# A plain write instead of an accumulating one for the first expert into each accumulator

## The chip, the cores and the metric

The kernel runs on one core of a Trainium2 chip. Its time is the device time of one launch in microseconds; of the kernel before there are three timed runs, with the median as its time. A profiled execution of the same kernel stands beside them, and every start time and duration of an instruction below comes from that one.

## The reference

The input `x` has 4 x 512 = 2048 tokens of 128 features. Three blocks follow each other, each added to the residual stream:

```python
x = x + 0.5 * ffn(layernorm(x))
x = x + attn(layernorm(x))
x = x + 0.5 * ffn(layernorm(x))       # the same weights again
```

`ffn` is a layer of 8 experts in which each expert picks its 256 tokens:

```python
xn = x * rsqrt(mean(x * x) + eps) * norm_weight
probs = softmax(xn @ router_w.T + router_b)              # [2048, 8]
gates, idx = top_k(probs.T, 256)                         # each expert's 256 tokens
ye = gelu(xn[idx] @ fc1.T + b1) @ fc2.T + b2             # [8, 256, 128]
out = zeros.at[idx].add(ye * gates)                      # a token may be picked by several experts, or by none
gate_sums = zeros.at[idx].add(gates)
return out / max(gate_sums, 1e-9)
```

Within one expert no token occurs twice. `attn` is a scan: nine doubling steps, each two small matrix products around a sine and cosine, with a norm by the row's maximum, and a projection at the end. It matters here only as what stands between the two expert layers. All is in float32.

## The kernel before, in words

The work runs as one program with five instruction streams (TensorE, VectorE, ScalarE, GpSimd, and SyncE for the plain DMAs), written out in order by hand; semaphores alone tie them together. `ffn_pe`, `ffn_act`, `ffn_dve` and the loop over `k` on GpSimd are the expert layer, run for k = 0 and k = 1 with the attention block between.

An expert layer has these stages. The tokens are normalised and routed; every token's row with its 8 probabilities (136 floats) is written to DRAM (`rows_dram`). The top 256 of each expert are found by a search over the bits of the probabilities, and VectorE writes the tokens of each expert's slots to `token_i`, 128 slots to a column, so two columns for each expert (L793).

Then the expert stage. GpSimd issues all its gathers first: `gather(f, k, e)` for experts 0 to 7, two indirect DMAs each (L434), each of which fetches 128 rows of `rows_dram` to `taken`. TensorE transposes them (L1032), VectorE scales them (L804), TensorE multiplies by fc1 (L1041), ScalarE applies the gelu (L543), TensorE multiplies by fc2 (L1055), VectorE adds the bias (L812) and multiplies by the gates into `y_gated` (L816). `y_gated` has four buffers, so from expert 4 on VectorE waits until the scatters of four experts earlier have landed.

After its sixteenth gather GpSimd issues the scatters, `scatter(f, k, e)` for experts 0 to 7, two indirect DMAs each (L446). There are two accumulators in DRAM for each layer, `acc_dram[k][0]` for even experts and `acc_dram[k][1]` for odd ones, 2048 rows of 512 bytes each. All four are filled with zeros near the start of the program, by four direct DMAs (L425). A scatter reads 128 rows of `y_gated` and adds each to the row of the accumulator that its index names. Ahead of an expert's two scatters GpSimd waits for two semaphores:

- `acc0` or `acc1`: the zeros and all earlier scatters into the same accumulator have landed (`acc_done(e // 2)`);
- `y`: the expert's output is ready.

When all even experts' scatters have landed, SyncE reads back the first two batches of `acc_dram[k][0]`, and when all odd ones have, the rest (L368). VectorE multiplies the sums by half the inverse gate sums and adds them to the residual (L833); for the last two batches GpSimd adds the two accumulators first (L463). The next block starts from there, or, in the second layer, the output is written.

Of the kernel before, what the change touches and what calls it, by code (L numbers as in the profile page):

```python
# [46 lines left out]
ALU = mybir.AluOpType  # L47
# [58 lines left out]
def build(nc, x, attn_w, attn_b, freq_w, freq_b, out_w, out_b, proj_w, proj_b, identity,  # L106
          norm_w, router_wt, router_b, blob, fc2_b, const_f, const_i, out):
    ctx = ExitStack()
    with ctx:
        def sb(name, shape, dt=F32):  # L110
            return ctx.enter_context(nc.sbuf_tensor(name, shape, dt))
# [82 lines left out]
        y_gated = sb("y_gated", [P, 4, CT, C])  # L194
# [122 lines left out]
        def acc_done(experts):  # L317

            return 16 + 16 * CT * experts
# [70 lines left out]
        def attention_setup(chain):  # L390

            g = nc.gpsimd
            chain.eng.wait_ge(s_const, 16 * 5)
            chain.eng.wait_ge(s_wts, 16 * 11)

            g.tensor_copy(q[:, :, 0:PAD], ident_col[:, :].rearrange("p (a b) -> p a b", a=1)
                          .to_broadcast([P, BATCHES, PAD])).then_inc(s_attn_setup, 1)

            g.tensor_scalar(freq_sb[:, :, :], freq_in[:, :, :], PER_TURN, None, ALU.mult).then_inc(s_attn_setup, 1)
            g.tensor_scalar(freq_col[:, :], freq_col[:, :], PER_TURN, None, ALU.mult).then_inc(s_attn_setup, 1)  # L400

            rest = rows3[:, :, :].rearrange("p a c -> p (a c)")
            for n in range(3):
                chain.link(g.tensor_copy(parts3[:, n, :], rest))
                if n < 2:
                    chain.link(g.tensor_tensor(rest3[:, n, :], rest, parts3[:, n, :], ALU.subtract))
                    rest = rest3[:, n, :]
            third = const("third")
            for n in range(3):
                chain.link(g.tensor_scalar(pick3[:, n, :], parts3[:, n, :], third[:, n:n + 1], None, ALU.mult))  # L410
            chain.link(g.tensor_tensor(pick3[:, 0, :], pick3[:, 0, :], pick3[:, 1, :], ALU.add))
            g.tensor_tensor(bias3[:, :, :].rearrange("p a c -> p (a c)"), pick3[:, 0, :], pick3[:, 2, :], ALU.add)\
                .then_inc(s_attn_setup, 1)

        @block.gpsimd
        def _(pool):
            chain = Chain(pool, s_pool)
            nc.gpsimd.memset(ones3[:, :], 1.0).then_inc(s_setup, 1)
            nc.gpsimd.memset(acc_sb[:, 0, :, :], 0.0).then_inc(s_zeros, 1)

            pool.wait_ge(s_zeros, 1)
            pool.wait_ge(s_const, 16 * 5)
            for k in range(2):
                for par in range(2):
                    pool.dma_start(acc_dram[k][par].rearrange("(p t) c -> p (t c)", p=P),  # L425
                                   acc_sb[:, 0, :, :].rearrange("p t c -> p (t c)")).then_inc(ffn[k][f"acc{par}"], 16)
            attention_setup(chain)

            def gather(f, k, e):

                pool.wait_ge(f["token"], e // 2 + 1)
                for c in range(CT):
                    n = e * CT + c
                    nc.gpsimd.indirect_dma_start(  # L434
                        out=taken[:, e, c, :], out_offset=None, in_=rows_dram[k],
                        in_offset=bass.IndirectOffsetOnAxis(ap=token_i[:, n:n + 1], axis=0))\
                      .then_inc(f[f"taken{e}"], 16)

            def scatter(f, k, e):

                pool.wait_ge(f[f"acc{e % 2}"], acc_done(e // 2))

                pool.wait_ge(f["y"], e + 1)
                for c in range(CT):
                    n = e * CT + c
                    nc.gpsimd.indirect_dma_start(  # L446
                        out=acc_dram[k][e % 2], out_offset=bass.IndirectOffsetOnAxis(ap=token_i[:, n:n + 1], axis=0),
                        in_=y_gated[:, e % 4, c, :], in_offset=None, compute_op=ALU.add).then_inc(f[f"acc{e % 2}"], 16)

            for k in range(2):  # L450
                f = ffn[k]
                pool.wait_ge(f["rows"], 16 * 2)

                for e in range(EXPERTS):
                    gather(f, k, e)
                for e in range(EXPERTS):
                    scatter(f, k, e)

                for b in (2, 3):
                    tiles = slice(b * TPB, (b + 1) * TPB)  # L460
                    pool.wait_ge(f[f"back0_{b}"], 16)
                    pool.wait_ge(f[f"back1_{b}"], 16)
                    nc.gpsimd.tensor_tensor(acc_sb[:, 1, tiles, :], acc_sb[:, 0, tiles, :], acc_sb[:, 1, tiles, :],  # L463
                                            ALU.add).then_inc(f["summed"], 1)
# [753 lines left out]
```

## Time and profile before

| | |
|---|---|
| time, median of 3 runs | 360.43 us (359.63 to 360.61) |
| the profiled execution's own time | 358.79 us |
| its span | 357.0 us |
| TensorE busy | 224.7 us (63% of the span) |
| VectorE busy | 215.4 us (60%) |
| ScalarE busy | 163.7 us (46%) |
| GpSimd busy | 98.6 us (28%) |
| GpSimd's share of the chain that ended last | 19% |
| DMA packets, all queues | 26663 |
| of these the software queue | 6208 |

The span is what lies between the first and the last recorded event of the profiled execution; its own time has a little around it. Start times are in microseconds from the span's start. An engine's busy share says how much it works, the chain that ended last says when the end waited for it: the chain is followed back from the last instruction, at each step to what released it or to the instruction before it on its engine. "Issue" in these views is idle time in which the engine waited for nothing that the profile shows. The profile's POOL is GpSimd, DVE is VectorE, ACT is ScalarE, PE is TensorE. The granted clock of TensorE is 1.00 at 2.4 GHz and 0.50 at 1.2 GHz.

### The profile page before, as it was taken

To read this page: it belongs to the slowest core of one execution; us is meant where nothing else is said; L and a number is where in the kernel's file an instruction comes from. 1 tells how busy PE (TensorE), PEld (TensorE's weight loads), DVE (VectorE), ACT (ScalarE), POOL (GpSimd) and SP (SyncE) were. 2 spreads that over 40 slices of the span, in tenths; PEclk is the share of its full clock that TensorE was granted. 3 is DMA by queue.
4 is the path that set the end of the run, shared out by engine and by line. 5 is a ranking of instruction groups with operands and counts; after the bars stand their busy time and mean duration, and the time that the engine had idled before them with its cause. 6 is when DMAs were issued, how large, how long until landed. Compare 5 with 4: busy or idle time off the path is not lost.

```text
span 357.0 us, 5471 instructions
## 1 busy us (share of the span) xinstructions
PE 224.7 (63%) x1760; PEld 172.1 (48%) x1760; DVE 215.4 (60%) x786; ACT 163.7 (46%) x367; POOL 98.6 (28%) x91
## 2 busy tenths in 40 slices
PE   0960033999400789999999999986820219997000
PEld 0860032899300436666666666655710207997000
DVE  5747774234217917888888888899457761333053
ACT  2644412444200487887778887724544133342000
POOL 2245006778852000000000000000000047788802
PEclk9999999999855599999999999996555556999555
DMA  6999201234456000000000000000210002244484
GB/s 188 360 310 400 87 3 39 57 45 37 38 88 176 1 2 0 2 2 2 2 0 2 2 2 0 2 3 0 76 50 0 1 23 57 47 39 37 36 221 141
DMA packets 26663, 22.97 MB, mean 64 GB/s; under 512 B 3088, under 2 KB 24336, under 8 KB 26128
## 3 DMA queue, kind: packets, MB, share of 16 engines
q1 hardware_dynamic: 20432, 14.14, 12.8%
q0 software_dynamic: 6208, 8.52, 12.4%
q8 instruction: 14, 0.23, 0.3%
q14 instruction: 9, 0.07, 0.1%
HBM read 13.09 MB, written 9.57 MB: 63 GB/s over the span
## 4 chain that ended last, share of the span: by engine, by line
PE 37%; POOL 19%; DVE 18%; issue 11%; ACT 7%; DMA 5%; SPq 0%; DVEq 0%; POOLq 0%
POOL acc L446 11%; POOL taken L434 8%; PE quad L1089 6%; PE bank L1145 5%; PE quad L1128 5%; PE pair L1128 5%; ACT signs L519 4%; PE quad L1092 4%; PE pair L971 3%; PE bank L961 2%; DMA acc<-y_gated,token_i 2%; DMA acc_sb<-acc 2%; DVE stats L624 2%; DVE xres L833 2%; PE pair L1113 2%
## 5 line engine op out<-in xcount | busy, mean ns | idle before, releaser
L434 POOL DMA_INDIRECT taken<-rows,token_i x32 | 30.6, 957 | 205.9 <-DVE token_i L793 196.7
L446 POOL DMA_INDIRECT acc<-y_gated,token_i x32 | 50.0, 1562 | 9.8 <-issue 9.8
L543 ACT ACTIVATE hidden<-quad,weights 128x256 f32<-128x256 f32 x64 | 26.8, 470 | 42.9 <-PE quad L1041 42.6
L1041 PE MATMUL quad<-taken_t,weights 128*128 128x256 f32 x128 | 35.2, 424 | 1.6 <-DVE taken_t L804 1.6
L961 PE MATMUL bank<-cf,normed 128*128 128x128 f32 x48 | 11.0, 400 | 39.4 <-DVE normed L655 39.3
L833 DVE SCALAR_TENSOR_TENSOR xres<-acc_sb,gate_sum,xres 128x128 f32<-128x128 f32 x48 | 14.5, 367 | 29.1 <-DMA acc_sb<-acc 26.6
L1055 PEld LDWEIGHTS pair<-weights,hidden 128*128 128x128 f32 x256 | 30.8, 192 | 0.7
L1055 PE MATMUL pair<-weights,hidden 128*128 128x128 f32 x256 | 30.8, 275 | 0.0
L812 DVE TENSOR_TENSOR y_sum<-pair,fc_bias 128x256 f32<-128x256 f32 x16 | 6.8, 424 | 38.2 <-PE pair L1055 38.2
L1041 PEld LDWEIGHTS quad<-taken_t,weights 128*128 128x128 f32 x128 | 26.0, 214 | 6.7 <-DVE taken_t L804 3.2
L474 ACT ACTIVATE normed<-xres,shift_by,newton 128x128 f32<-128x128 f32 x24 | 9.9, 482 | 40.7 <-DVE shift_by L648 40.7
L961 PEld LDWEIGHTS bank<-cf,normed 128*128 128x128 f32 x48 | 8.4, 205 | 41.2 <-DVE normed L655 31.4
L883 DVE SCALAR_TENSOR_TENSOR frac<-turns,phase 128x256 f32<-128x256 f32 x36 | 15.3, 425 | 17.6 <-ACT turns L559 17.2
L556 ACT ACTIVATE phase<-quad,freq_col 128x256 f32<-128x256 f32 x36 | 17.0, 473 | 17.7 <-PE quad L1092 17.7
L519 ACT ACTIVATE signs<-quad,cand_neg 128x1024 bf16<-128x1024 f32 x14 | 15.6, 1113 | 19.0 <-DVE cand_neg L708 15.9
L1000 PE MATMUL bank<-enough,same_bf 128*128 128x1 bf16 x14 | 2.6, 184 | 34.2 <-DVE enough L720 34.2
L1145 PE MATMUL bank<-cf,q_tok 128*128 128x128 f32 x144 | 23.6, 287 | 0.0
L1089 PE MATMUL quad<-q,freq_sb 128*64 128x256 f32 x144 | 23.5, 404 | 0.0
L587 ACT ACTIVATE q<-bank 128x512 f32<-128x512 f32 x36 | 20.9, 580 | 4.3 <-PE bank L1145 4.3
L1092 PE MATMUL quad<-q,freq_sb 128*64 128x256 f32 x144 | 21.7, 379 | 0.0
L1128 PE MATMUL quad<-out_w_sb,waves 64*128 64x128 f32 x288 | 20.9, 285 | 1.0 <-ACT waves L594 1.0
L1128 PEld LDWEIGHTS quad<-out_w_sb,waves 64*128 64x128 f32 x288 | 17.5, 187 | 8.0 <-ACT waves L594 8.0
(153 smaller groups left out, 475.8 us busy)
## 6 DMA issues: line engine op xcount, KB each, us to landing
weights<-in_blob SPq DMA_DIRECT2D x8, 514.0 KB, 8.6
acc<-acc_sb POOLq DMA_DIRECT2D x4, 1024.0 KB, 8.1
acc_sb<-acc SPq DMA_DIRECT2D x16, 256.0 KB, 3.9
rows<-normed SPq DMA_DIRECT2D x4, 544.0 KB, 3.9
xres<-in_x SPq DMA_DIRECT2D x4, 256.0 KB, 3.6
out<-xres SPq DMA_DIRECT2D x4, 256.0 KB, 3.1
fc_bias<-in_fc_b SPq DMA_DIRECT2D x1, 512.0 KB, 6.0
taken<-rows,token_i POOLq DMA_INDIRECT x32, 2.6
```

The lines of the kernel that those rows point to most:

```text
L434: nc.gpsimd.indirect_dma_start(out=taken[:, e, c, :], out_offset=None, in_=rows_dram[k], in_offset=bass.IndirectOffsetOnAxis(ap=token_i[:, ...
L446: nc.gpsimd.indirect_dma_start(out=acc_dram[k][e % 2], out_offset=bass.IndirectOffsetOnAxis(ap=token_i[:, n:n + 1], axis=0), in_=y_gated[: ...
L519: chain.link(nc.scalar.activation(signs[:, :], quad[:, :, :].rearrange("p a b -> p (a b)")[:, own_tiles * P:TOKENS], ACT.Sign, bias=cand_n ...
L543: ins = nc.scalar.activation(hidden[:, e % 2, ft, :], quad[:, 2 * (e % 2) + half, t * CAP:(t + 1) * CAP], ACT.Gelu, bias=weights[:, e, FF ...
L833: ins = nc.vector.scalar_tensor_tensor(xres[:, g, :], acc_sb[:, par, g, :], gate_sum[:, g:g + 1], xres[:, g, :], ALU.mult, ALU.add)
L961: ins = nc.tensor.transpose(bank[b % 2][:, t * P:(t + 1) * P], normed[:, b * TPB + t, 0:C], ident)
L1041: ins = nc.tensor.matmul(quad[:, 2 * (e % 2) + ft // 2, (ft % 2) * CAP:(ft % 2 + 1) * CAP], weights[:, e, ft * P:(ft + 1) * P], taken_t[:, ...
L1055: ins = nc.tensor.matmul(bank[2 + e % 2][:, c * P:(c + 1) * P], hidden[:, e % 2, ft, c * P:(c + 1) * P], weights[:, e, FF + ft * C:FF + (f ...
L1089: nc.tensor.matmul(quad[half * NF:(half + 1) * NF, b % 2, 0:HALF], freq_sb[:, 1, :], q[:, b, PAD + half * HALF:PAD + (half + 1) * HALF], s ...
L1092: ins = nc.tensor.matmul(quad[half * NF:(half + 1) * NF, b % 2, 0:HALF], freq_sb[:, 0, :], q[:, b, PAD + half * HALF - shift:PAD + (half + ...
L1128: nc.tensor.matmul(z_ps[:, half, t * P:(t + 1) * P], waves[rows, b % 2, wave, t * P:(t + 1) * P], out_w_sb[rows, wave, :], start=t == 0 an ...
L1145: ins = nc.tensor.transpose(bank[b % 2][:, t * P:(t + 1) * P], q_tok[:, b % 2, t, :], ident)
```

## The change

In both expert layers the scatters of experts 0 and 1, the first into the even and the first into the odd accumulator, are no longer accumulating DMAs but plain ones: they write the 128 rows where the accumulating ones add them to rows of zeros. The scatters of experts 2 to 7 still add. The zeros are still written, since rows that neither expert picks have to hold them, and every wait stays. The order of the instructions is the same on every engine; the lines behind L448 have numbers that are one higher.

```diff
             def scatter(f, k, e):
                 pool.wait_ge(f[f"acc{e % 2}"], acc_done(e // 2))
                 pool.wait_ge(f["y"], e + 1)
                 for c in range(CT):
                     n = e * CT + c
                     nc.gpsimd.indirect_dma_start(
                         out=acc_dram[k][e % 2], out_offset=bass.IndirectOffsetOnAxis(ap=token_i[:, n:n + 1], axis=0),
-                        in_=y_gated[:, e % 4, c, :], in_offset=None, compute_op=ALU.add).then_inc(f[f"acc{e % 2}"], 16)
+                        in_=y_gated[:, e % 4, c, :], in_offset=None,
+                        compute_op=ALU.bypass if e < 2 else ALU.add).then_inc(f[f"acc{e % 2}"], 16)
```

## Rows read from the trace of the kernel before

**Rows 1.** The page's chain that ended last: shares of the span by line.
```profile
POOL acc L446 11%; POOL taken L434 8%; PE quad L1089 6%; PE bank L1145 5%; PE quad L1128 5%; PE pair L1128 5%; ACT signs L519 4%; PE quad L1092 4%; PE pair L971 3%; PE bank L961 2%; DMA acc<-y_gated,token_i 2%; DMA acc_sb<-acc 2%; DVE stats L624 2%; DVE xres L833 2%; PE pair L1113 2%
```

**Rows 2.** GpSimd's groups: count, busy us, mean ns of one, idle before, releaser.
```profile
L446 POOL DMA_INDIRECT acc<-y_gated,token_i x32 | 50.0, 1562 | 9.8 <-issue 9.8
L434 POOL DMA_INDIRECT taken<-rows,token_i x32 | 30.6, 957 | 205.9 <-DVE token_i L793 196.7 <-issue 9.1
...
L425 POOL DMA_DIRECT2D acc<-acc_sb x4 | 2.4, 602 | 6.3 <-DMA router_bias<-in_router_b 6.3
```

**Rows 3.** GpSimd in order of time, first expert stage: start us, us, instruction, idle before.
```profile
73.42 0.94 POOL L434 DMA_INDIRECT taken<-rows,token_i  x1 [0.30 <-issue]
74.67 1.63 POOL L446 DMA_INDIRECT acc<-y_gated,token_i  x1 [0.30 <-issue]
76.60 1.56 POOL L446 DMA_INDIRECT acc<-y_gated,token_i  x1 [0.31 <-issue]
...
82.17 1.55 POOL L446 DMA_INDIRECT acc<-y_gated,token_i  x1 [0.30 <-issue]
...
85.88 1.55 POOL L446 DMA_INDIRECT acc<-y_gated,token_i  x1 [0.31 <-issue]
...
102.61 1.55 POOL L446 DMA_INDIRECT acc<-y_gated,token_i  x1 [0.30 <-issue]
```

**Rows 4.** VectorE in order of time: the outputs of experts 2 and 3.
```profile
76.88 0.48 DVE L816 TENSOR_SCALAR y_gated<-y_sum,taken 128x128 f32<-128x128 f32 x2
...
80.61 0.80 DVE L816 TENSOR_SCALAR y_gated<-y_sum,taken 128x128 f32<-128x128 f32 x2
```

**Rows 5.** DMA queues from 78 to 81.7 us: packets, MB, share.
```profile
q0 software_dynamic: 288, 0.13, 40.9%
```

**Rows 6.** DMA queues from 295 to 305 us.
```profile
q0 software_dynamic: 256, 0.56, 26.5%
```

**Rows 7.** The page's DMA issues: count, KB each, median us from issue to landing.
```profile
acc<-acc_sb POOLq DMA_DIRECT2D x4, 1024.0 KB, 8.1
...
taken<-rows,token_i POOLq DMA_INDIRECT x32, 2.6
acc<-y_gated,token_i POOLq DMA_INDIRECT x32, 3.3
```

**Rows 8.** The chain that ended last in order of time, 100 to 132 us.
```profile
102.61 3.90 DMA acc<-y_gated,token_i
...
106.52 2.65 DMA acc_sb<-acc
...
120.17 3.61 PE pair L1113 x4
...
128.41 1.91 PE pair L1113 x4
```

**Rows 9.** GpSimd in order of time, second expert stage.
```profile
307.63 0.95 POOL L434 DMA_INDIRECT taken<-rows,token_i  x1 [0.30 <-issue]
...
310.18 1.63 POOL L446 DMA_INDIRECT acc<-y_gated,token_i  x1 [0.30 <-issue]
312.11 1.58 POOL L446 DMA_INDIRECT acc<-y_gated,token_i  x1 [0.30 <-issue]
313.99 1.56 POOL L446 DMA_INDIRECT acc<-y_gated,token_i  x1 [0.30 <-issue]
315.86 1.56 POOL L446 DMA_INDIRECT acc<-y_gated,token_i  x1 [0.31 <-issue]
...
338.25 1.56 POOL L446 DMA_INDIRECT acc<-y_gated,token_i  x1 [0.30 <-issue]
```

**Rows 10.** VectorE in order of time, second expert stage: expert 2's output.
```profile
312.30 0.48 DVE L816 TENSOR_SCALAR y_gated<-y_sum,taken 128x128 f32<-128x128 f32 x2
```

**Rows 11.** Stretches: length, busy us (count) by engine, granted clock, DMA share, GB/s.
```profile
96.31:118.20 21.89, 0.00 (x0) 0.00 (x0) 10.61 (x47) 0.99 (x3) 9.16 (x7) 0.50 0.51 111
118.23:123.20 4.97, 4.97 (x12) 2.99 (x13) 4.76 (x26) 1.82 (x4) 0.00 (x0) 0.50 0.01 2
124.00:130.00 6.00, 5.35 (x24) 2.58 (x23) 2.26 (x10) 5.51 (x12) 0.00 (x0) 1.00 0.01 3
```

## The prediction

> **What bounds the kernel now.** I read the chain that ended last first [rows 1]. GpSimd's scatter at L446 is its largest single line, 11% of the span, and its gather at L434 has another 8%, although GpSimd is the least busy engine. So the expert stages are where it matters. Next come GpSimd's instruction groups [rows 2]: 32 scatters of 1562 ns and 32 gathers of 957 ns, and before the scatters 9.8 us of idle time in all, 0.3 us each, with "issue" as its only cause. Then GpSimd in order of time in the first expert stage [rows 3]. The reader is to see a comb without a gap: the last gather starts at 73.42, the first scatter at 74.67, 1.25 us later, and from there each scatter starts 1.86 us after the one before it (the fifth at 82.17, the sixteenth at 102.61). No scatter waits for an expert's output, since the outputs are there long before [rows 4]: expert 2's second half ends at 76.88 + 0.48 = 77.36 and its first scatter starts only at 82.17; expert 3's ends at 80.61 + 0.80 = 81.41 and its scatter starts at 85.88. So this stage lasts as long as the sum of GpSimd's own instructions. The second stage is the same comb, from 310.18 to 338.25 [rows 9].
>
> What follows the comb hangs on its last instruction by one chain [rows 8]: the scatter issued at 102.61 has landed 3.90 us later, the read-back takes 2.65 us more, and VectorE's residual and TensorE's work follow. In the second layer the same steps end the kernel. Each microsecond off a comb is therefore a microsecond off the span, unless something new is waited for.
>
> **The change part by part.** No instruction is added, removed or moved. In each expert stage four of the sixteen scatters (two each of experts 0 and 1) become plain writes; twelve stay as they are, and so do all waits, the one for the zeros too. What can change is the price of 8 instructions on GpSimd and the time that their rows take to land.
>
> *Price of a plain indirect write on GpSimd.* The trace of before has none. Its nearest relative is the gather: also indirect by a column of indices, also 128 rows (544 bytes each instead of 512), also without arithmetic, 0.94 us in the first stage and 0.95 in the second [rows 3, 9]. The other neighbour is the accumulating scatter, with the same direction and the same rows, 1.55 us. What sets these two apart is either the adding or the direction (indices on the side that is written). The packets speak for the adding: from 78 to 81.7 us, in which two scatters land, the software queue moves 288 packets, 144 for each, one for every row and 16 over [rows 5]; from 295 to 305 us eight gathers land in 256 packets, 32 each [rows 6], which is 16 for the 128 rows if 16 are over again. That rows go one by one because they are added to is my inference, and it makes the plain write a relative of the gather. I take the gather's price. The ends: from above 1.55 us, as now (nothing in the rows suggests that leaving the adding out makes it dearer); from below 0.60 us, the mean of GpSimd's direct DMAs [rows 2], which would need an indexed write to be much cheaper than an indexed read.
>
> *Sum for the first stage.* The four scatters that change take 1.63 + 1.56 + 1.55 + 1.55 = 6.29 us (the third and fourth are as the fifth in rows 3), and at 0.94 each 3.76. That is 2.53 us less; the 0.30 us between two instructions stays. Second stage: 1.63 + 1.58 + 1.56 + 1.56 = 6.33 [rows 9] against 4 x 0.95 = 3.80, again 2.53. The first scatter is 0.08 us dearer than the later ones (1.63 against 1.55), and now there are two kinds with a first one each, so I take off 0.08 in each stage: 2.45 each, 4.9 us in all.
>
> *What could be late next.* Expert 2's first scatter would start at 82.17 - 2.45 = 79.7. It waits for three things: for GpSimd itself, which sets 79.7; for expert 2's output at 77.36, 2.3 us earlier; and for the landing of expert 0's two scatters, since both go to the same accumulator. The second of these would be issued at 74.67 + 1.25 = 75.92, so it is late only if it takes over 3.8 us to land. Gathers land after 2.6 us and scatters after 3.3 at the median [rows 7], the last one, beside read-backs, after 3.90 [rows 8]: at 2.6 it is there at 78.5, at 3.3 at 79.2, at 3.9 it costs 0.1 us. I take none. Behind this instruction stand all later scatters of the stage, so what is lost here is lost for good. Expert 3's output ends at 81.41 for a start at 85.88 - 2.45 = 83.4, 2.0 us of room. In the second stage expert 2's output ends at 312.30 + 0.48 = 312.78 [rows 10] for a start at 315.86 + 1.86 - 2.45 = 315.3, 2.5 us. The outputs follow each other every 3.73 us (76.88 and 80.61 in rows 4) and two scatters take 2 x 1.86, so the room stays about the same for the later experts, and GpSimd stays the bound. This cover ends where a stage saves more than 85.88 - 81.41 = 4.47 us, which this change doesn't. VectorE's outputs of experts 4 and up wait for landings of experts 0 and up, which come earlier.
>
> The page DMA: Bandwidth & Descriptors of the Trainium skill (Anatomy of one DMA, the GpSimd path) gives a transfer a fixed 2.0 us plus its bytes over 436 GB/s, for 64 KB an estimate of 2.15 us. The gathers' 2.6 us [rows 7] are above it, and by either figure the landing is in time.
>
> *After the comb.* Read-backs, residual and norm depend on the landings alone and begin 2.45 us earlier. TensorE's clock is one thing that needn't shift in step. In its pause from 96.31 to 118.20 the granted clock is 0.50; it is still 0.50 from TensorE's return at 118.23 to 123.20, and 1.00 from 124 on [rows 11]. If the rise came 2.45 us sooner or later as measured from TensorE's return, that much work of the chain would run at the other level, of which one takes about twice the time of the other (L1113 takes 3.61 us for four at 0.50 and 1.91 at 1.00 [rows 8]): 1.3 us either way. I take zero and keep the 1.3 us for the range. In the second expert stage TensorE's work hides behind the comb.
>
> **The sum.** The profiled execution took 358.79 us for a span of 357.0, so one like it would take 358.79 - 4.9 = 353.9. The timed runs have their median 1.64 us above the profiled one, at 360.43, and the prediction is for that: 360.43 - 4.9 = 355.5 us. The timed runs lie up to 1 us apart (359.63 to 360.61); about 0.3% (1.1 us) is what a measurement can tell from no change.
>
> **The rivals.**
>
> *The direction costs, not the adding.* A plain write then holds GpSimd for 1.55 us, the comb stays, and so does the time, 360.4. For it: scatter and gather differ in both, and no row separates them. Against it: 144 packets against 32 for as many rows [rows 5, 6]. It could also be half of each: at 1.25 us a write the change gives 8 x 0.3 = 2.4 us and 358.0.
> The same section of that page of the Trainium skill calls descriptor generation small, and says that many descriptors can be emitted before the incremental cost shows; by that rule GpSimd's time would hardly depend on what it emits, and the time would stay at 360.4. The rows speak against it, with 0.94 against 1.55 us for as many rows [rows 3]; what chance it has is in this rival's.
>
> *The plain writes are cheaper still.* At a direct DMA's 0.60 us the saving is 6.29 - 2.40 = 3.89 and 6.33 - 2.40 = 3.93, 7.8 in all: 352.6. Against it: a column of indices has to be read and 128 addresses made, as in the gather.
>
> *The landing becomes the wait, and the kernel is slower.* The place is expert 2's first scatter, behind expert 0's plain writes. It decides from 3.8 us of landing on, and at 3.8 + 2.45 = 6.2 us a stage has lost its whole gain. The longest median of GpSimd's DMAs is 8.1 us, for the zeros [rows 7]. Were it the plain rows' price, expert 2 would start at 75.92 + 8.1 = 84.0 instead of 82.17, 1.9 us late in each stage: 364.2. For it: writes of this kind aren't in the trace. Against it: gathers of as many rows land in 2.6 us, and the 8.1 us belong to a transfer of 1024 KB beside three like it.
>
> **How the numbers follow.** Forecast (about 0.95 us a write, 355.5): 0.72. Half of it (358.0): 0.10. No saving (360.4): 0.10. Cheaper (352.6): 0.05. Slower (364.2): 0.03. The forecast's own range, with the clock's 1.3 us and the spread of the runs, is 354.0 to 357.0. The range 353.8 to 358.6 takes in the half case and leaves out 0.18. Faster by over 0.3%: 0.72 + 0.10 + 0.05 = 0.87; within: 0.10; slower: 0.03.
>
> **What would show it.** In the profile of the changed kernel GpSimd's timeline has, after the last gather, four scatters about 1.25 us apart and then twelve 1.86 us apart, the last at about 100.2 instead of 102.61; in the second stage the last one is 4.9 us earlier than 338.25. The 32 scatters' busy time falls from 50.0 to about 45.2 us [rows 2], and their idle time stays "issue". The software queue loses (144 - 32) x 8 = 896 packets. The prediction is wrong if the first scatter takes 1.55 us, if a gap stands ahead of the fifth scatter with the accumulator's landing as its releaser, or if TensorE's clock rises other than 5 us after its return and the second layer's comb starts other than 2.45 us earlier.

## The result and the profile after

The changed kernel takes 355.33 us (median of 4 runs, 354.9 to 355.49) where the kernel before takes 360.39 (median of 4, 359.63 to 360.61). The ratio is 0.9856, with a 95% interval from 0.9834 to 0.9877: 5.1 us or 1.4% faster. The forecast was 355.5.

The profiled execution took 355.18 us with a span of 353.4. Its page: the software queue (packets, MB, share), the chain that ended last by engine and by line, and the scatters' group (count, busy us, mean ns, idle before):

```profile
q0 software_dynamic: 5312, 8.52, 11.2%
...
PE 41%; DVE 21%; POOL 14%; issue 10%; ACT 7%; DMA 6%; SPq 0%; DVEq 0%; POOLq 0%
POOL acc L446 9%; PE quad L1090 6%; PE bank L1146 5%; PE quad L1129 5%; PE pair L1129 5%; POOL taken L434 4%; ACT signs L520 4%; PE quad L1093 4%; PE pair L972 3%; PE quad L1042 3%; DVE stats L625 2%; DMA acc<-y_gated,token_i 2%; DVE xres L834 2%; DMA acc_sb<-acc 2%; PE bank L962 2%
...
L446 POOL DMA_INDIRECT acc<-y_gated,token_i x32 | 45.3, 1415 | 9.8 <-issue 9.4
```

The scatters are busy for 4.7 us less than in [rows 2], at the same 9.8 us of idle time. The software queue has 6208 - 5312 = 896 packets less for the same 8.52 MB. GpSimd in order of time in the first stage, the counterpart of [rows 3]:

```profile
73.31 0.94 POOL L434 DMA_INDIRECT taken<-rows,token_i  x1 [0.30 <-issue]
74.56 1.00 POOL L446 DMA_INDIRECT acc<-y_gated,token_i  x1 [0.30 <-issue]
75.86 0.98 POOL L446 DMA_INDIRECT acc<-y_gated,token_i  x1 [0.30 <-issue]
77.14 0.97 POOL L446 DMA_INDIRECT acc<-y_gated,token_i  x1 [0.30 <-issue]
78.41 0.96 POOL L446 DMA_INDIRECT acc<-y_gated,token_i  x1 [0.30 <-issue]
79.68 1.60 POOL L446 DMA_INDIRECT acc<-y_gated,token_i  x1 [0.30 <-issue]
...
100.16 1.55 POOL L446 DMA_INDIRECT acc<-y_gated,token_i  x1 [0.31 <-issue]
```

The reader is to see four teeth of the comb (a scatter and the 0.30 us of idle time behind it) of about 1.28 us each, no gap before the fifth, and the last scatter at 100.16 instead of 102.61. In the second stage the first is at 308.48 (before: 310.18) and the last at 334.17 (before: 338.25 [rows 9]).

Where the span's 3.6 us between these two profiled executions came from can be read by subtracting start times along the chain. The chain in order of time after (start, us, what), in four places that answer to [rows 8] and to the end of the kernel:

```profile
100.16 4.09 DMA acc<-y_gated,token_i
104.27 2.67 DMA acc_sb<-acc
...
115.32 0.17 DVE shift_by L649
...
126.72 1.91 PE pair L1114 x4
```

```profile
334.17 3.91 DMA acc<-y_gated,token_i
...
339.61 4.92 DMA acc_sb<-acc
```

And of the kernel before, the same view at the two of these places that were not among the rows:

```profile
117.01 0.17 DVE shift_by L648
...
343.63 4.45 DMA acc_sb<-acc
```

The head start is 2.45 us at the last scatter (of which 0.12 was there at the first gather already, 54.41 against 54.53, where nothing had changed yet), 2.25 once it has landed (4.09 us against 3.90), 1.69 at VectorE's `shift_by`, and the same 1.69 at TensorE's L1114. In the second layer it grows to 4.08 at the last scatter, is 4.02 at the read-back, and 3.6 at the end, since the last read-back takes 4.92 us instead of 4.45. So the two combs gave 4.7 us and about 1.1 us of that was lost on the way in this execution. The medians are 5.1 us apart and the two profiled executions 3.6, because the profiled execution of the kernel before was the fastest of all its runs here, 358.79 us against a median of 360.39, while that of the changed kernel is 0.15 us from its median.

### The profile page after: what moved, and what is told of

It is laid out like the page before. It is cut to its first block, busy times and chain, and to the rows that moved or that the text cites. A ratio compares the mean times of both kernels' runs of the same rounds, so it can differ in the third digit from the quotient of the medians.

```text
span 353.4 us, 5471 instructions
## 1 busy us (share of the span) xinstructions
PE 223.0 (63%) x1760; PEld 171.1 (48%) x1760; DVE 215.8 (61%) x786; ACT 164.0 (46%) x367; POOL 93.9 (27%) x91
## 3 DMA queue, kind: packets, MB, share of 16 engines
q0 software_dynamic: 5312, 8.52, 11.2%
## 4 chain that ended last, share of the span: by engine, by line
PE 41%; DVE 21%; POOL 14%; issue 10%; ACT 7%; DMA 6%; SPq 0%; DVEq 0%; POOLq 0%
POOL acc L446 9%; PE quad L1090 6%; PE bank L1146 5%; PE quad L1129 5%; PE pair L1129 5%; POOL taken L434 4%; ACT signs L520 4%; PE quad L1093 4%; PE pair L972 3%; PE quad L1042 3%; DVE stats L625 2%; DMA acc<-y_gated,token_i 2%; DVE xres L834 2%; DMA acc_sb<-acc 2%; PE bank L962 2%
## 5 line engine op out<-in xcount | busy, mean ns | idle before, releaser
L446 POOL DMA_INDIRECT acc<-y_gated,token_i x32 | 45.3, 1415 | 9.8 <-issue 9.4
L1042 PE MATMUL quad<-taken_t,weights 128*128 128x256 f32 x128 | 34.2, 415 | 1.8 <-DVE taken_t L805 1.8
L834 DVE SCALAR_TENSOR_TENSOR xres<-acc_sb,gate_sum,xres 128x128 f32<-128x128 f32 x48 | 14.5, 368 | 26.2 <-DMA acc_sb<-acc 23.2
```

The source lines that it names most:

```text
L446: nc.gpsimd.indirect_dma_start(out=acc_dram[k][e % 2], out_offset=bass.IndirectOffsetOnAxis(ap=token_i[:, n:n + 1], axis=0), in_=y_gated[: ...
L834: ins = nc.vector.scalar_tensor_tensor(xres[:, g, :], acc_sb[:, par, g, :], gate_sum[:, g:g + 1], xres[:, g, :], ALU.mult, ALU.add)
L1042: ins = nc.tensor.matmul(quad[:, 2 * (e % 2) + ft // 2, (ft % 2) * CAP:(ft % 2 + 1) * CAP], weights[:, e, ft * P:(ft + 1) * P], taken_t[:, ...
```

## The experiments

All start from the changed kernel unless their text says otherwise. Where only one run is given, the spread of its time is not known, and the profile's rows carry the argument. Theory A is the prediction's: GpSimd's price for a scatter is set by the adding, and the combs' sums set the time.

**One layer alone.**

```diff
-                        compute_op=ALU.bypass if e < 2 else ALU.add)
+                        compute_op=ALU.bypass if e < 2 and k == 0 else ALU.add)
```

> Only the first expert layer's scatters of experts 0 and 1 are plain; the second layer's add as before. Theory A (each comb is worth its own sum, and what leads to the next stage shifts with it): half of the gain, 2.4 us, so about 357.9 beside a before of 360.4; in its profile the first comb is like that of the changed kernel (four starts 1.28 apart), the second like before, and the attention's start is 1.7 to 2.4 us earlier. Theory B (what is gained in the first layer is given back on the way through the attention block, by clock or by VectorE, and the gain is the second layer's): within 0.5 us of before.

Measured: 358.28 us (median of 5, 356.73 to 358.84) beside 360.62, ratio 0.9934 (0.9906 to 0.9962), so 2.3 us of gain (by the interval, between 1.4 and 3.4). Its first comb ends with a scatter at 100.17 (before: 102.61). Its second one starts at 308.18, 2.0 us earlier than before, and has sixteen teeth of about 1.87 us again:

```profile
308.18 1.62 POOL L446 DMA_INDIRECT acc<-y_gated,token_i  x1 [0.31 <-issue]
```

Half the change gives half the gain, and it has come through the attention block: theory B, by which the attention block takes the first layer's gain back, falls.

**Every scatter plain.**

```diff
-                        compute_op=ALU.bypass if e < 2 else ALU.add)
+                        compute_op=ALU.bypass)
```

> All 32 scatters are plain writes, so rows that several experts pick keep only the last one's output: the sum over experts is left out. Theory A: all 16 of a comb cost 0.96 us, and as the scatters run ahead, GpSimd catches up with the outputs at about expert 5, from where it waits for VectorE's outputs: first a gap ahead of a scatter near 87 us, the last scatter near 94.5 instead of 100.2 in the first stage; 5.5 us a stage less than the changed kernel, so about 344 to 345. Rival (nothing but GpSimd's own time counts, no output is waited for): the last scatter 12 x 0.6 = 7.2 us earlier than in the changed kernel, about 341, without a gap.

Measured: 346.54 us in one run, above the 344 to 345 of theory A and well above the rival's 341. GpSimd from expert 3's second scatter on, first stage:

```profile
83.86 0.97 POOL L446 DMA_INDIRECT acc<-y_gated,token_i  x1 [0.30 <-issue]
85.68 0.97 POOL L446 DMA_INDIRECT acc<-y_gated,token_i  x1 [0.85 <-DVE y_gated L817]
86.96 0.97 POOL L446 DMA_INDIRECT acc<-y_gated,token_i  x1 [0.30 <-issue]
89.42 0.97 POOL L446 DMA_INDIRECT acc<-y_gated,token_i  x1 [1.49 <-DVE y_gated L817]
90.69 0.97 POOL L446 DMA_INDIRECT acc<-y_gated,token_i  x1 [0.30 <-issue]
92.93 0.97 POOL L446 DMA_INDIRECT acc<-y_gated,token_i  x1 [1.27 <-DVE y_gated L817]
94.20 0.97 POOL L446 DMA_INDIRECT acc<-y_gated,token_i  x1 [0.30 <-DVE y_gated L817]
```

VectorE's outputs of experts 4 and 5, same kernel:

```profile
84.45 0.48 DVE L817 TENSOR_SCALAR y_gated<-y_sum,taken 128x128 f32<-128x128 f32 x2
88.18 0.48 DVE L817 TENSOR_SCALAR y_gated<-y_sum,taken 128x128 f32<-128x128 f32 x2
```

The wait for the outputs is there, from expert 4 on, and the rival without a gap falls. But the last scatter is at 96.75 and not near 94.5, for two reasons. GpSimd doesn't start when an output ends: 84.93 to 85.68 is 0.75 us, 88.66 to 89.42 is 0.76. And TensorE ran its first experts a little later in this execution, so that the output of expert 4 ended at 84.93 instead of 83.91. The first comb ends 100.16 - 96.75 = 3.4 us earlier than in the changed kernel, and with TensorE's 1 us about 4.4, not the 5.5 of the expectation. The rows also show how to tell a real releaser: idle time of 0.30 us is there before every instruction of a comb whoever is named, as for the last row.

**Gathers that add.** This separates the adding from the direction. Besides the edit, `taken` is set to zero once at the start.

```diff
                         in_offset=bass.IndirectOffsetOnAxis(ap=token_i[:, n:n + 1], axis=0),
+                        compute_op=ALU.add)
```

> From the changed kernel, the 32 gathers add their rows to taken (zeroed at the start) instead of writing them; in the second layer the first layer's rows are still there, so its experts compute from wrong rows. Theory A (adding by itself sets GpSimd's price, whichever side is indexed): a gather takes 1.55 us instead of 0.95, moves 144 packets instead of 32, both combs are 16 x 0.6 = 9.8 us longer, and the time is about 375. Rival (what costs is adding to rows in DRAM, reached by an index): gathers stay near 0.95 us with 32 packets, and the time stays near 355.3.

Measured: 374.71 us in one run, where theory A said 375. The gathers' group and the software queue:

```profile
L435 POOL DMA_INDIRECT taken<-rows,token_i x32 | 49.7, 1552 | 206.2 <-DVE token_i L796 197.1 <-issue 9.1
```

```profile
q0 software_dynamic: 8896, 8.52, 13.4%
```

A gather that adds into SBUF costs GpSimd 1552 ns where one that writes costs 955, and has (8896 - 5312) / 32 = 112 packets more, 144 instead of 32. With the plain scatters of the changed kernel (0.97 us, 32 packets) all four corners are measured: the price and the packets go with the adding, and the direction is worth 0.01 to 0.02 us (1562 against 1552 ns with the adding, 973 against 953 where every scatter is plain). "The direction costs" is refuted. That the extra packets cause the extra time isn't shown; the two only go together.

**Landing as the wait, all scatters adding.**

```diff
-                for e in range(EXPERTS):
+                for e in (0, 2, 1, 3, 4, 5, 6, 7):
                     scatter(f, k, e)
```

(with `compute_op=ALU.add` throughout)

> All scatters add, as in the kernel before, but in the order of experts 0, 2, 1, 3, 4, 5, 6, 7, so that expert 2's and expert 3's scatters come directly behind those of expert 0 and 1, into the same accumulator. If the landing is a wait of its own behind each last scatter (3.3 us against a distance of 1.86), there is a stall of 1.5 us ahead of expert 2's and again ahead of expert 3's, with acc as its releaser: 3 us a layer, 6 us in all, about 366.4. Rival (scatters on one queue follow each other without loss even into the same accumulator): no stall, 360.4.

Measured: 367.68 us in one run. GpSimd's waits (us in total, times, longest):

```profile
POOL acc L446 <- DMA acc<-y_gated,token_i: 8.0, 4, 2.0
```

Four waits of 2.0 us where 0.3 stands otherwise are 6.8 us, and the time is 7.1 us above before; 6 were expected, for stalls of 1.5 us. A landing into the same accumulator is waited for in full: the mechanism of the slower rival exists.

**The same order with the plain writes.** The same edit to the changed kernel.

> The changed kernel (experts 0 and 1 plain) with the scatters in the order of experts 0, 2, 1, 3, 4, 5, 6, 7, so that the first accumulating scatters come directly behind the plain writes that they have to wait for. In the kernel that adds everywhere such an order cost 1.7 us for each of four waits. Theory A (a landing that is waited for costs what it costs: 2.3 us to land and 0.75 us from there to GpSimd's start, against a distance of 1.28): a stall of 1.8 us ahead of each of four scatters, 7.1 us in all, about 362.4, slower than the kernel before. Rival (plain writes are so quickly there that the wait is hidden or small): under 0.7 us each, about 355.3 to 358.

Measured: 360.2 us in one run. GpSimd around the first such wait, and the total:

```profile
75.85 0.98 POOL L446 DMA_INDIRECT acc<-y_gated,token_i  x1 [0.30 <-issue]
78.36 1.60 POOL L446 DMA_INDIRECT acc<-y_gated,token_i  x1 [1.53 <-DMA acc<-y_gated,token_i]
```

```profile
POOL acc L446 <- DMA acc<-y_gated,token_i: 6.2, 4, 1.6
```

The stall is 1.53 - 0.30 = 1.23 us, four of them 4.9, and 355.3 + 4.9 = 360.2. Neither theory had the size: A added 0.75 us for GpSimd's start behind a landing, which the outputs' waits show, but a wait that a landing ends doesn't. From a plain write's issue to a start that needed its landing it is 78.36 - 75.85 = 2.51 us. In the changed kernel's own order the distance is 79.68 - 75.86 = 3.8 us, so the landing has 1.3 us of room. And the order alone is worth as much as the whole change: with it the changed kernel is where the kernel before is.

**The changed kernel again.**

> The changed kernel once more, unaltered, for the size of the gain and its spread over executions: 355.3, ratio to before 0.986. Its profiled executions show whether GpSimd's sums at L464 again hold up VectorE's short operations of the first layer's norm (0.5 us in the first profile of this kernel).

Measured: 355.59 us (median of 4, 355.38 to 356.01) beside 360.36, ratio 0.9868 (0.985 to 0.9886). Its profile shows what took 0.5 us behind the first comb in the profile of the changed kernel. There, GpSimd's two sums at L464 and VectorE's short operations stand like this:

```profile
111.44 1.26 POOL L464 TENSOR_TENSOR acc_sb<-acc_sb 128x512 f32<-128x512 f32 x1 [9.72 <-DMA acc_sb<-acc]
...
112.02 0.70 DVE L637 TENSOR_SCALAR newton<-mv 128x8 f32<-128x8 f32 x1
112.76 0.17 DVE L638 TENSOR_SCALAR newton<-newton 128x8 int32<-128x8 int32 x1
112.96 0.17 DVE L641 TENSOR_TENSOR newton<-newton 128x8 f32<-128x8 f32 x1
112.98 1.27 POOL L464 TENSOR_TENSOR acc_sb<-acc_sb 128x512 f32<-128x512 f32 x1 [0.29 <-DMA acc_sb<-acc]
113.16 1.12 DVE L642 TENSOR_TENSOR newton<-newton 128x8 f32<-128x8 f32 x1
```

Operations of 0.17 us take 0.70 and 1.12 and end when GpSimd's sum ends (112.70, 114.25). Before, only the second sum met one of them (L640, 1.12 us). In the second profile of the changed kernel no short operation is hit, but four residual operations are:

```profile
110.29 2.15 DVE L834 SCALAR_TENSOR_TENSOR xres<-acc_sb,gate_sum,xres 128x128 f32<-128x128 f32 x4
110.92 1.36 POOL L464 TENSOR_TENSOR acc_sb<-acc_sb 128x512 f32<-128x512 f32 x1 [8.77 <-DMA acc_sb<-acc]
```

They take 2.15 us where four take 1.14 otherwise. So VectorE loses 0.9 to 1.5 us to these sums in each of the three profiles, before and after; where they fall depends on when the read-backs land. The page SBUF — State Buffer of the Trainium skill (SBUF: two separate sides, on the port pair that VectorE and GpSimd share) says that a VectorE operation with two SBUF inputs and a GpSimd operation that reads SBUF exclude each other for the whole instruction. The rows of L642 and L834, which have two such inputs, agree. L637 has one tensor input and was held all the same, 0.70 us instead of 0.17; these rows don't show why.

**More plain writes: four accumulators a layer.** In each layer experts 2 and 3 get accumulators of their own, `acc_dram[k][2]` and `[3]`; in short:

```diff
-                pool.wait_ge(f[f"acc{e % 2}"], acc_done(e // 2))
+                par, nth = (e, 0) if e < 4 else (e % 2, e // 2 - 1)
...
-                        compute_op=ALU.bypass if e < 2 else ALU.add)
+                        compute_op=ALU.bypass if e < 4 else ALU.add)
...
+                for par in (2, 3):
+                    sp.wait_ge(s_acc[par], 16 * 2 + 16 * CT * (k + 1))
+                    sp.dma_start(acc_sb[:, 3 - par, :, :], acc_dram[k][par].rearrange("(t p) c -> p t c", p=P))\
+                      .then_inc(s_back[par], 16)
...
+                def ahead(par, b):
+                    dve.wait_ge(s_back[par], 16 * (k + 1))
+                    add_gated(b, 3 - par).then_inc(s_ahead, 1)
...
+                ahead(2, 0)
+                ahead(2, 1)
                 output(EXPERTS - 2)
+                ahead(2, 2)
                 output(EXPERTS - 1)
```

The other five batches follow expert 7's output. The last read-backs also wait until VectorE has added what stands in the buffers that they overwrite.

> From the changed kernel: experts 2 and 3 get accumulators of their own in each layer and are plain writes too; experts 4 to 7 add into the first two. The four new fills with zeros are issued once the weights have landed; each new accumulator is read back by one DMA of 1 MB as soon as its expert has landed, during the comb, and VectorE adds it to the residual in its gaps. Theory A: 4 x 0.58 = 2.3 us less in each comb, less up to 1 us where outputs of experts 4 to 6 come too late (they are waited for with 0.75 us to start), so 1.3 to 2.3 us a layer and 350.7 to 352.7 us. Rival (the read-backs and VectorE's added 16 operations of 0.29 us in each layer cost on the path what the comb gives): 355 or more.

Measured: 354.99 us (median of 4), ratio 0.9856 (0.9837 to 0.9875), no more gain than the changed kernel's. Theory A's 350.7 to 352.7 is missed, and the time is the rival's 355. VectorE and GpSimd around expert 6's output, first stage:

```profile
89.72 2.19 DVE L879 SCALAR_TENSOR_TENSOR xres<-acc_sb,gate_sum,xres 128x128 f32<-128x128 f32 x8 [1.64 <-DMA acc_sb<-acc]
91.83 0.42 DVE L841 TENSOR_TENSOR y_sum<-pair,fc_bias 128x256 f32<-128x256 f32 x1
92.29 0.54 DVE L845 TENSOR_SCALAR y_gated<-y_sum,taken 128x128 f32<-128x128 f32 x2
```

```profile
93.57 1.66 POOL L471 DMA_INDIRECT acc<-y_gated,token_i  x1 [0.77 <-DVE y_gated L845]
```

I had put VectorE's additions ahead of expert 6's output, and they waited for a read-back until 89.72. The scatter behind that output starts at 93.57, again 0.74 us after the output's end. In the second stage the gap there is 1.47 us. So the next kernel has the additions later:

```diff
-                ahead(2, 0)
-                ahead(2, 1)
                 output(EXPERTS - 2)
-                ahead(2, 2)
+                ahead(2, 0)
                 output(EXPERTS - 1)
```

Behind expert 7's output VectorE now adds expert 3's four batches and then expert 2's other three.

> The kernel with four accumulators a layer, but VectorE adds expert 2's first batch only behind expert 6's output and everything else behind expert 7's. In the last run two batches stood ahead of expert 6's output, waited for the read-back until 89.7 us, and GpSimd's scatter of expert 6 stood 1.5 us. Theory A (that order was what ate the gain): the gap ahead of expert 6's scatter is under 0.4 us, the last scatter of the first stage is at 97.7 to 98.1 instead of 99.26, and each layer is 1.2 to 1.5 us shorter: 352.0 to 352.6, below both kernels. Rival (VectorE's 16 added operations, 4.6 us after TensorE's last output instead of before it, or the longer landings beside the read-backs, take the path instead): 354.5 or more.

Measured: 354.40 us (median of 5, 353.43 to 354.64) beside 360.23, ratio 0.983 (0.9815 to 0.9846). That is 0.9 to 1.2 us below the changed kernel's two medians. Its interval stays just under that of the changed kernel's second measurement (from 0.985) and overlaps the first one's (from 0.9834), so it is the fastest kernel here by a margin that is only just seen. Theory A's 352.0 to 352.6 is missed; the time is almost the rival's 354.5. In the first stage the gap before expert 6 is gone. What replaced it stands in GpSimd's rows, the last two scatters of the first stage and the last two of the second:

```profile
96.52 1.55 POOL L472 DMA_INDIRECT acc<-y_gated,token_i  x1 [0.30 <-DMA acc<-y_gated,token_i]
98.38 3.10 POOL L472 DMA_INDIRECT acc<-y_gated,token_i  x1 [0.30 <-issue]
```

```profile
330.40 1.69 POOL L472 DMA_INDIRECT acc<-y_gated,token_i  x1 [1.95 <-DMA acc<-y_gated,token_i]
332.40 3.38 POOL L472 DMA_INDIRECT acc<-y_gated,token_i  x1 [0.30 <-issue]
```

VectorE's additions and SyncE's read-backs in the first stage:

```profile
95.77 9.90 DVE L878 SCALAR_TENSOR_TENSOR xres<-acc_sb,gate_sum,xres 128x128 f32<-128x128 f32 x36 [2.45 <-DMA acc_sb<-acc]
```

```profile
98.03 8.32 SPq L372 DMA_DIRECT2D acc_sb<-acc  x8
```

and the chain of the second stage:

```profile
323.16 6.98 DMA acc<-y_gated,token_i
```

The last scatter of a stage takes twice its time, 3.10 and 3.38 us. VectorE's additions alone don't explain it, since the scatter at 96.52 stands wholly beside them and takes 1.55. SyncE's read-backs alone don't either. In the changed kernel they stand beside the scatter at 100.16, with VectorE idle up to 103.20, and that scatter takes 1.55:

```profile
99.65 7.72 SPq L368 DMA_DIRECT2D acc_sb<-acc  x8
```

The slow ones stand beside both, and so do the last scatters of the kernel with the earlier additions, 2.06 and 3.11 us; what holds GpSimd there isn't shown. And one scatter of expert 5, issued at 323.16 while a read-back of 1 MB is in flight, takes 6.98 us to land, so that the next into the same accumulator waits. That is the slower rival's wait, though behind an adding scatter and not a plain one; no run separates the read-back from the other work beside that landing.

## Why the prediction was right, point by point

- **The comb is GpSimd's own sum, and each microsecond off it comes off the span.** Right, by the medians. One layer alone gives 2.3 us, both 4.8 and 5.1; gathers that add cost 9.6 us a layer (374.71 - 355.4 over two) for 16 x 0.60.
- **Price of a plain write, the gather's 0.94 to 0.95.** Slightly low: 1.00, 0.98, 0.97, 0.96. The term with its 0.08 for the first one was 3.84 us for four in the first stage and is 3.91; the first adding one behind them takes 1.60, not 1.63. The first comb, from first gather to last scatter, is 2.33 us shorter and the second, from first to last scatter, 2.38, where 2.45 each was forecast. Most of the difference is a slip in the forecast's own sum: if each kind has a first one that is 0.08 dearer, the plain ones cost 3.84 us and the first adding one behind them 0.08 more than the 1.55 it had, so 0.16 comes off the 2.53 and not 0.08. That gives 2.37 a stage.
- **Packets.** Right to the packet: 896 less. The inference that rows go one by one when they are added to is now backed by the gathers that add, 144 packets instead of 32.
- **What could be late next.** Right that nothing was. The room was sized partly wrong: the outputs' room of 2.0 us has to hold 0.75 us for GpSimd to start. The trace of before shows this at the first gather, which starts 0.8 us behind the index column, and I had not charged it; the cover that was to end at 4.47 us a stage ends that much sooner. The landing's room is 1.3 us, about as worked out. The estimate from the Trainium skill's page DMA: Bandwidth & Descriptors (Anatomy of one DMA), 2.15 us for 64 KB, comes near what plain writes show: 2.2 us at the least and 2.3 at the median where all are plain. The same section calls descriptor generation small and says that many descriptors can be emitted before the incremental cost shows. If GpSimd's time is that generation, the rows are against it: 0.97 against 1.55 us for 128 rows, in both directions.
- **After the comb everything shifts in step, but for the clock.** This step missed, and one of the prediction's own signs of being wrong came: the clock rises other than 5 us after TensorE's return, and the second layer's comb starts 1.70 us earlier (308.48 against 310.18) and not 2.45. But the two have different causes. In the changed kernel TensorE returns at 116.55, and the granted clock is 0.50 (1.2 GHz) to 121.10 and 1.00 from 121.30 on, at most 4.8 us after the return. Before, [rows 11] leave the rise open between 123.20 and 124; in finer stretches the clock is still 0.50 up to 123.60 and 0.94 from there to 123.80, so it comes 5.4 us after the return at 118.23. The change doesn't set this distance: in the second profile of the changed kernel it is 5.6 us (return at 116.83, 0.50 to 122.40). The earlier rise moved nothing on the path: the head start is 1.69 us at the first half's `shift_by`, ahead of TensorE's return, and still 1.69 at L1114. The step to which the 1.3 us in the range were given was covered by VectorE, whose `shift_by` for the second half ends at 124.94 before and 123.25 after, again 1.69 apart. What did not shift in step is what I hadn't named: VectorE's hold-ups beside GpSimd's sums (0.5 us more in the first profile of the changed kernel than before) and the spread of the last landing and read-back (0.2 and 0.5 us).

```profile
116.55:121.10 4.55, 4.55 (x12) 2.70 (x13) 4.41 (x24) 1.82 (x4) 0.00 (x0) 0.50 0.01 2
121.30:127.00 5.70, 4.67 (x22) 2.20 (x22) 2.67 (x14) 4.98 (x11) 0.00 (x0) 1.00 0.00 0
```

(stretches of the changed kernel, columns as in [rows 11])

- **The sum.** 4.9 us forecast at the median, 5.1 and 4.8 measured. For the profiled execution 353.9 was forecast and 355.18 came, 1.3 us off: 0.2 in the combs, 1.1 in the steps behind them. At the median this doesn't show, since the step from the profiled execution to the median, 1.64 us before, is 0.15 us after. Part of the close hit is thus luck: that step was carried over as if it belonged to the kernel. With the first ones charged as above the combs give 4.7 us and the forecast would have been 355.7.
- **Rivals.** "Direction" and "cheaper still" are refuted by the prices. "Landing" was possible and had 1.3 us to spare; with another order the wait is there, 1.23 us ahead of each of four scatters behind plain writes and 1.7 behind adding ones.

## What to carry to other kernels

When an engine's own instructions stand end to end, sum them, and then look for the form of the same work that is cheaper to issue: an indirect DMA that adds costs GpSimd 1.55 us for 128 rows of 512 bytes and a plain one 0.97, so the first writer of each row set should write and not add, as long as every row that it misses is zeroed and the first adding one waits until it has landed. Before counting on more of it, charge 0.75 us for an instruction of GpSimd that really waits for VectorE, and keep a distance of 2.5 us between a plain write and the first one that must find it landed. A profiled execution can lie at the edge of its kernel's spread (here 1.6 us below the median), which is a third of such a gain: subtract start times along the chain before explaining a difference between two spans.

## What the runs showed of the hardware that I had not expected

- An indirect gather that adds costs and packs like a scatter that adds: 1552 ns and 144 packets, against 955 ns and 32.
- GpSimd starts 0.74 to 0.76 us after the VectorE instruction it waited for has ended, while behind a landing the profile shows 0.22 to 0.27 us from landed to started.
- A chain can name a releaser that released nothing. In the changed kernel's chain TensorE's share is 41% against 37 in the page before. In its GpSimd rows (the first one below) expert 1's scatter at 311.06 is put down to an output; but the output that ended at 310.85 is expert 2's, and expert 1's ended at 307.03 (the second row, of VectorE). The idle time there is the 0.30 us of every tooth, so nothing was waited for.

```profile
311.06 0.97 POOL L446 DMA_INDIRECT acc<-y_gated,token_i  x1 [0.30 <-DVE y_gated L817]
```

```profile
306.54 0.49 DVE L817 TENSOR_SCALAR y_gated<-y_sum,taken 128x128 f32<-128x128 f32 x2
```

- A scatter issued beside both VectorE's unbroken additions of two SBUF inputs and SyncE's last read-backs holds GpSimd for 3.10 to 3.38 us instead of 1.55; beside either of them alone it took 1.55. And one landing beside a 1 MB read-back took 6.98 us instead of 3.3.
